# Turning seven groups of normalised inputs by DMA transposes instead of TensorE transposes

**Profile.** One profiled execution on the slowest core, in us unless ns is written; L12 is line 12 of the kernel. 1 busy time (PEld: TensorE's weight loads), 2 busy tenths in 40 slices (PEclk: granted clock), 3 DMA queues, 4 the chain that ended last, 5 costly groups with the idle time before them and its releaser, 6 DMA issues.

```text
span 771.7 us, 15509 instructions
## 1 busy us (share of the span) xinstructions
PE 749.0 (97%) x6726; PEld 665.4 (86%) x6726; DVE 664.5 (86%) x524; ACT 309.8 (40%) x223; POOL 399.5 (52%) x159
## 2 busy tenths in 40 slices
PE   6979999999999999999999999999999999999798
PEld 5868787888888888888888888888888888888687
DVE  6986999898888888898888888988888889888983
ACT  3665344433443244324433343344424432443471
POOL 4224465656546654665556555654566466554430
PEclk8999999999999999999999999999999999999999
DMA  9201120020303021020303002030302002000001
GB/s 310 59 0 28 29 70 1 15 69 1 82 2 83 2 52 31 14 68 0 82 0 82 0 19 62 0 82 0 82 0 56 25 14 69 1 29 2 28 1 42
DMA packets 79587, 30.66 MB, mean 40 GB/s; under 512 B 66496, under 2 KB 79552, under 8 KB 79552
## 3 DMA queue, kind: packets, MB, share of 16 engines
q1 hardware_dynamic: 79552, 30.15, 14.6%
HBM read 25.95 MB, written 4.19 MB: 39 GB/s over the span
## 4 chain that ended last, share of the span: by engine, by line
PE 85%; DVE 10%; DMA 2%; issue 1%; SPq 1%; ACT 0%; DVEq 0%
PE seg_ps L762 38%; PE acc_ps L795 13%; PE acc_ps L797 13%; PE acc_ps L796 13%; DVE group_max L525 4%; PE g_ps L751 2%; DMA edges<-in_adj 2%; DVE score L519 2%; DVE score L543 1%; SPq L252 1%; PE seg_ps L795 1%; PE seg_ps L797 1%; PE seg_ps L796 1%; PE max_ps L778 1%; PE seg_ps L789 1%
## 5 line engine op out<-in xcount | busy, mean ns | idle before, releaser
L311 POOL TENSOR_TENSOR p_lo<-score,p_hi 128x2048 f16<-128x2048 f32 x60 | 245.2, 4087 | 283.7 <-ACT p_hi L418 283.7
L412 ACT ACTIVATE score<-score,log_p_scale,neg_a_norm 128x2048 f32<-128x2048 f32 x64 | 134.0, 2094 | 393.6 <-DVE score L543 393.6
L795 PE MATMUL acc_ps<-v_hi,p_hi 128*128 128x257 f16 x960 | 263.3, 274 | 0.0
L797 PE MATMUL acc_ps<-v_hi,p_lo 128*128 128x257 f16 x960 | 262.2, 273 | 0.0
L796 PE MATMUL acc_ps<-v_lo,p_hi 128*128 128x256 f16 x960 | 261.4, 272 | 0.0
L525 DVE TENSOR_REDUCE group_max<-score 128x256 f32<-128x2048 f32 x64 | 242.8, 3793 | 2.1
L519 DVE COPY_PREDICATED score<-edges,seg_ps 128x1024 f32<-128x1024 uint8 x128 | 167.4, 1310 | 62.8 <-PE seg_ps L762 61.0
L762 PE MATMUL seg_ps<-gT_hi,hT_hi 128*128 128x256 f16 x1024 | 195.9, 273 | 1.9 <-DVE score L519 1.9
L762 PE MATMUL seg_ps<-gT_lo,hT_hi 128*128 128x256 f16 x1024 | 195.7, 273 | 0.0
L762 PE MATMUL seg_ps<-gT_hi,hT_lo 128*128 128x256 f16 x1024 | 195.7, 273 | 0.0
L543 DVE SCALAR_TENSOR_TENSOR score<-max_ps,score 128x2048 f32<-128x2048 f32 x64 | 146.3, 2288 | 5.2 <-PE max_ps L778 3.8
(11 more groups left out here) (89 smaller groups left out, 396.6 us busy)
## 6 DMA issues: line engine op xcount, KB each, us to landing
edges<-in_adj SPq DMA_DIRECT2D x16, 1024.0 KB, 5.9
score<-in_x SPq DMA_DIRECT2D x8, 512.0 KB, 7.6
x_res<-in_x SPq DMA_DIRECT2D x16, 256.0 KB, 5.9
out<-y SPq DMA_DIRECT2D x15, 256.0 KB, 2.2
p_hi<-in_Wq SPq DMA_DIRECT2D x1, 256.0 KB, 3.9
p_hi<-in_Wk SPq DMA_DIRECT2D x1, 256.0 KB, 4.6
p_hi<-in_Wv SPq DMA_DIRECT2D x1, 256.0 KB, 4.8
out<-y SPq DMA_DIRECT2D x2, 128.0 KB, 1.7
```

The costliest lines, as they stand in the source:

```text
L311: pool.tensor_tensor(p_lo[:, chunks, :], score[par][:, chunks, :], p_hi[:, chunks, :], ALU.subtract).then_inc(lo_ready, 1)
L412: act.activation(group, group, ACT.Exp, bias=log_p_scale[:, 0:1], scale=neg_a_norm[:, 0:1]).then_inc(exp_ready, 1)
L795: pe.matmul(sums_ps(b, t)[:, 0:D + 1], p_hi[:, c, tile], v_hi[:, c, 0:D + 1], start=(c == 0), stop=False)
L797: return pe.matmul(sums_ps(b, t)[:, 0:D + 1], p_lo[:, c, tile], v_hi[:, c, 0:D + 1], start=False, stop=(c == CHUNKS - 1))
```

**Timings so far.**

| | before |
|---|---|
| median of 3 runs | 773.58 us (772.36 to 773.74) |
| the profiled execution, its own time | 773.46 us |
| its span in the profile | 771.7 us |
| mean granted TensorE clock | 0.991 |
| TensorE busy | 749.0 us (97%) |
| VectorE busy | 664.5 us (86%) |
| ScalarE busy | 309.8 us (40%) |
| GpSimd busy | 399.5 us (52%) |
| DMA queue q1, share of 16 engines | 14.6% |

**Computes.**

```python
h = jnp.maximum(_layernorm(x, axis=-1), 0.0)
q = h @ Wq.T;  k = h @ Wk.T;  v = h @ Wv.T
mask = adj.T
scores = jnp.where(mask, q @ k.T, -1e30)
attn = jnp.where(mask, jax.nn.softmax(scores, axis=1), 0.0)
out = x + attn @ v
```

**Patch.** Group 0 goes as before. For groups 1 to 7 ScalarE's normalisation applies the ReLU itself, ScalarE copies the group to f16 (`h_hi`), GpSimd subtracts to get `h_lo`, and SP issues one DMA transpose of each, 256 KB, into `hT_hi` and `hT_lo`, whose layout becomes chunk, then feature half. Four buffers for `h_hi` and `h_lo` lie in the upper halves of `p_hi` and `p_lo`. The load of the second block's edges is issued after group 4's transposes.

```diff
-        hT_hi = sb("hT_hi", [P, KC, N], F16)
-        hT_lo = sb("hT_lo", [P, KC, N], F16)
+        hT_hi = sb("hT_hi", [P, CHUNKS, KC, P], F16)
+        hT_lo = sb("hT_lo", [P, CHUNKS, KC, P], F16)
...
+        h_hi = [p_hi[:, 16 + XG * i:16 + XG * (i + 1), :] for i in range(4)]
+        h_lo = [p_lo[:, 16 + XG * i:16 + XG * (i + 1), :] for i in range(4)]
...
+            def turn_h(g):
+                cols = slice(g * XG, (g + 1) * XG)
+                for h, hT, ready in ((h_hi, hT_hi, h_hi_ready), (h_lo, hT_lo, h_lo_ready)):
+                    sp.wait_ge(ready, g)
+                    sp.dma_start_transpose(hT[:, cols, :, :].rearrange("p c k t -> p (c k) t"),
+                                           h[g % 4].rearrange("p c d -> p (c d)")).then_inc(hT_loaded[g - 1], 16)
...
             load_edges(0, 0)
-            stage(0, 0)
+            for g in range(1, XGROUPS):
+                turn_h(g)
+                if g == 4:
+                    stage(0, 0)
...
+            def split_h_lo(g):
+                pool.wait_ge(h_hi_ready, g)
+                if g > 4:
+                    pool.wait_ge(hT_loaded[g - 5], 32)
+                pool.tensor_tensor(h_lo[g % 4], x_in[:, g * XG:(g + 1) * XG, :], h_hi[g % 4],
+                                   ALU.subtract).then_inc(h_lo_ready, 1)
+
+            split_h_lo(1)
+            split_h_lo(2)
             for g in range(XGROUPS):
+                if g + 3 < XGROUPS:
+                    split_h_lo(g + 3)
...
-                    act.activation(x_in[:, c, :], x_in[:, c, :], ACT.Identity, bias=shift_x[:, c:c + 1],
-                                   scale=rstd[:, c:c + 1]).then_inc(xn_ready, 1)
+                    act.activation(x_in[:, c, :], x_in[:, c, :], ACT.Identity if g == 0 else ACT.Relu,
+                                   bias=shift_x[:, c:c + 1],
+                                   scale=rstd[:, c:c + 1]).then_inc(xn_ready if g == 0 else h_ready, 1)
...
+            def split_h_hi(g):
+                act.wait_ge(h_ready, XG * g)
+                if g > 4:
+                    act.wait_ge(hT_loaded[g - 5], 32)
+                act.activation(h_hi[g % 4], x_in[:, g * XG:(g + 1) * XG, :], ACT.Copy).then_inc(h_hi_ready, 1)
...
             for g in range(XGROUPS):
-                if 0 < g < XGROUPS - 1:
-                    group_hT_hi(g + 1)
                 if g in BATCH_AT:
                     batch_std(BATCH_AT[g])
                 if 0 < g < XGROUPS - 2:
                     normalise(g + 2)
+                    split_h_hi(g + 2)
...
-                if 0 < g < XGROUPS - 1:
-                    group_hT_lo(g + 1)
                 mask(0, 0, g)
...
             for g in range(XGROUPS):
-                if g > 0 and g + 1 < XGROUPS:
-                    turn_x(g + 1)
-                pe.wait_ge(hT_ready, g + 1)
+                if g > 0:
+                    pe.wait_ge(hT_loaded[g - 1], 32)
                 wait_reuse(pe, scores_masked, g)
                 scores(0, g)
```

More of the change, by code:

```diff
@@ L173, in attention_layer @@
         xT_ready = sem("xT_ready")
+        h_ready = sem("h_ready")
+        h_hi_ready = sem("h_hi_ready")
+        h_lo_ready = sem("h_lo_ready")
+        hT_loaded = [sem(f"hT_loaded{g}") for g in range(1, XGROUPS)]
         hT_hi_ready = sem("hT_hi_ready")
@@ L344, in _ @@
                 if g == XGROUPS - 2:
-                    pool.wait_ge(xT_ready, XGROUPS)
+                    pool.wait_ge(xT_ready, 1)
+                    pool.wait_ge(h_lo_ready, XGROUPS - 1)
                 if g >= XGROUPS - 2:
@@ L361, in normalise, with hT_hi_of @@
                 for c in range(g * XG + first, g * XG + end):
-                    act.activation(x_in[:, c, :], x_in[:, c, :], ACT.Identity, bias=shift_x[:, c:c + 1],
-                                   scale=rstd[:, c:c + 1]).then_inc(xn_ready, 1)
-            def hT_hi_of(g, k):
-                act.activation(hT_hi[:, k, g * BANK:(g + 1) * BANK], xT_ps[k][:, :],
-                               ACT.Relu).then_inc(hT_hi_ready, 1)
[L369 to L372, removed]
+                    act.activation(x_in[:, c, :], x_in[:, c, :], ACT.Identity if g == 0 else ACT.Relu,
+                                   bias=shift_x[:, c:c + 1],
+                                   scale=rstd[:, c:c + 1]).then_inc(xn_ready if g == 0 else h_ready, 1)
+            def hT_hi_of(k):
+                act.activation(hT_hi[:, 0:XG, k, :], xT_ps[k][:, :].rearrange("p (c t) -> p c t", c=XG),
+                               ACT.Relu).then_inc(hT_hi_ready, 1)
+            def split_h_hi(g):
[3 more added lines that the diff above has]
+                act.activation(h_hi[g % 4], x_in[:, g * XG:(g + 1) * XG, :], ACT.Copy).then_inc(h_hi_ready, 1)
             act.preload_act_table(ACT.Sqrt)
@@ L381, in _ @@
             act.wait_ge(xT_ready, 1)
-            hT_hi_of(0, 0)
+            hT_hi_of(0)
             act.wait_ge(a_total_ready, 1)
@@ L385, in _ @@
                            scale=OPERAND_SCALE ** -2).then_inc(a_norm_ready, 1)
-            hT_hi_of(0, 1)
+            hT_hi_of(1)
             act.wait_ge(inv_a_ready, 1)
@@ L442, in _ @@
             normalise(1, 1)
+            split_h_hi(1)
             act.wait_ge(wvT_ready, 1)
@@ L445, in _ @@
                            ACT.Copy).then_inc(wvT_hi_ready, 1)
-            group_hT_hi(1)
             batch_std(2)
             normalise(2)
+            split_h_hi(2)
             for g in range(XGROUPS):
-                if 0 < g < XGROUPS - 1:
-                    group_hT_hi(g + 1)
                 if g in BATCH_AT:
@@ L496, in batch_rstd, with first_hT_lo @@
                                          ALU.mult, ALU.mult).then_inc(rstd_ready, 1)
-            def group_hT_lo(g):
+            def first_hT_lo():
                 for k in range(KC):
[L500 to L503, removed]
+                    dve.wait_ge(hT_hi_ready, k + 1)
+                    last = dve.scalar_tensor_tensor(hT_lo[:, 0:XG, k, :],
+                                                    xT_ps[k][:, :].rearrange("p (c t) -> p c t", c=XG), 0.0,
+                                                    hT_hi[:, 0:XG, k, :], ALU.max, ALU.subtract)
                 last.then_inc(hT_ready, 1)
@@ L644, in _ @@
             dve.tensor_scalar(neg_a_norm[:, :], a_norm[:, :], -1.0, None, ALU.mult).then_inc(neg_a_ready, 1)
-            group_hT_lo(0)
+            first_hT_lo()
             dve.wait_ge(inv_a_ready, 1)
@@ L662, in _ @@
                               wvT_hi[:, :, :].rearrange("p k d -> p (k d)"), ALU.subtract).then_inc(wv_ready, 1)
-            group_hT_lo(1)
             batch_rstd(2)
@@ L699, in _, with turn_x @@
         def _(pe):
-            def turn_x(g):
-                wait_reuse(pe, hT_ready, g)
+            def turn_x():
                 for c in range(XG):
-                    if g == 0 and c >= ACT_CHUNKS:
+                    if c >= ACT_CHUNKS:
                         pe.wait_ge(xn_rest_ready, 1)
                     else:
-                        pe.wait_ge(xn_ready, c + 1 + (ACT_CHUNKS + (g - 1) * XG if g else 0))
+                        pe.wait_ge(xn_ready, c + 1)
                     for k in range(KC):
                         last = pe.transpose(xT_ps[k][:, c * P:(c + 1) * P],
-                                            x_in[:, g * XG + c, k * P:(k + 1) * P], ident[:, :])
+                                            x_in[:, c, k * P:(k + 1) * P], ident[:, :])
                 last.then_inc(xT_ready, 1)
@@ L724, in _ @@
             last.then_inc(a_ps_ready, 1)
-            turn_x(0)
+            turn_x()
             pe.wait_ge(a_sumsq_ready, 1)
@@ L751, in project_g @@
                         last = pe.matmul(g_ps[:, m * Q:(m + 1) * Q], a[:, k, m * P:(m + 1) * P],
-                                         h[:, k, bass.ds(b * Q, Q)],
+                                         h[:, bass.ds(b * QT, QT), k, :],
                                          start=(i == 0), stop=(i == len(passes) - 1))
@@ L761, in scores @@
                     for i, (h, q, k) in enumerate(passes):
-                        last = pe.matmul(segment_ps(b, s)[:, j * Q:(j + 1) * Q], h[:, k, c * P:(c + 1) * P],
+                        last = pe.matmul(segment_ps(b, s)[:, j * Q:(j + 1) * Q], h[:, c, k, :],
                                          q[:, k, :], start=(i == 0), stop=(i == len(passes) - 1))
@@ L788, in project_v @@
                     for i, (h, w, k) in enumerate(passes):
-                        last = pe.matmul(seg_ps[1][:, j * D:(j + 1) * D], h[:, k, c * P:(c + 1) * P],
+                        last = pe.matmul(seg_ps[1][:, j * D:(j + 1) * D], h[:, c, k, :],
                                          w[:, k, :], start=(i == 0), stop=(i == len(passes) - 1))
@@ L886, in _ @@
             turn_wv()
-            turn_x(1)
             spread_norms()
```

**After the run.** About level: a run takes 0.18% more time than it did.

| | before | after |
|---|---|---|
| median of 20 runs of each | 773.79 us (771.51 to 775.47) | 775.05 us (772.76 to 777.35) |
| ratio after to before | | 1.0018, 95% interval 1.001 to 1.0027 |
| the profiled execution, its own time | 773.46 us | 776.05 us |
| its span in the profile | 771.7 us | 774.2 us |
| TensorE busy | 749.0 us | 745.6 us |

The kernel is slower by 0.18%, 1.3 us between the medians, although TensorE has 3.4 us less work and VectorE 6.7 us less.

The account below looks back on a forecast made before the run. The first block's pass was held by hand-overs among TensorE, VectorE and ScalarE, the rest bound by TensorE. Group 6's scores near 61.5 us instead of 64.3 were to save 3 us at the end: 770.6 us, range 766 to 792.

Parts of the forecast that it names:

- the square root for groups 6 and 7: VectorE's statistics in the first block: at 54.17 us before, said to come about 2 us earlier without hT_lo.
- the subtraction's own 2.06 us: Work added per group on GpSimd, called idle, in the first block; priced by the like-sized v_lo subtraction.
- The sum: Group 6 in the first block: square root, rstd, normalise, split, subtraction, transpose; scores near 61.5 us instead of 64.3.
- the edges that landed at 25.9 us: First block: first transposes queue behind these edges, so group 1 arrives near 29 to 30 us; TensorE wants it at 27.
- the strongest way to slower: First block's transposes run one after another, 14 x 5.9 = 83 us; group 7 near 109 us, kernel about 813 us.
- the stated range: Whole kernel's time: 766 to 792 us, likeliest 770.6 us.

**Why the prediction was wrong.**

**The outcome and its main cause.** The forecast was 770.6 us, 3 us faster; the kernel took 775.05 us and is 0.18% slower (1.001 to 1.0027). The main cause is that the work which was taken from TensorE came back as GpSimd work that blocks VectorE, whose order of work paces this stage (TensorE's waits ahead of the scores of groups 1, 3 and 5, 7.5 us in all, ended with a mask of VectorE): with GpSimd's subtraction left out for two of the seven groups alone (their low halves then hold other numbers), the kernel took 772.90 us, 0.9989 of the kernel before (0.998 to 0.9998). The second cause is TensorE's clock. The turns had filled part of its waits; without them, in the profiled execution, it waits 2.1 us ahead of the scores of group 6, where it had not waited, and runs them with a granted clock of 0.62 instead of 1.00, and it starts the scores of group 3 behind a wait of 2.8 us, at 0.64. With both taken out, the waits filled with idle matmuls and those two subtractions left out, the kernel took 771.31 us, 0.9970 of the kernel before (0.9961 to 0.998): 0.30% of the 0.4% that were forecast. The blocking is the larger of the two: taking it out brings 0.29% without the fills and 0.33% beside them, with intervals that lie apart, and the fills bring 0.15% and 0.19%, with intervals that overlap or touch. The longer hand-over of the last groups, told below, brought 0.26% when it was shortened alone; it was not run together with the other two, so what it adds to them is not shown, nor that it weighs less than the blocking.

**The step that failed.** The prediction let the square root for groups 6 and 7 "come about 2 us earlier without hT_lo". Counted from the `gT_lo` of block 0 it came at 35.7 us in both kernels, so not earlier at all. VectorE did lose four pairs of `hT_lo` ahead of it, 5.1 us. But two of its instructions over 4 elements waited for GpSimd, 2.5 us, so TensorE could start the scores of group 3 only 0.75 us earlier (24.03 us after that `gT_lo` in place of 24.78), and the low clock took this back: they took 4.2 us in place of 3.4. The fourth pair had filled a part of VectorE's wait for these scores, so its removal only made the wait longer, 2.9 us in place of 1.3. The prediction called GpSimd idle and priced only the subtraction's own 2.06 us (measured 2.13); it did not ask what else reads SBUF beside it.

Such a rule is written down: the Trainium skill, "SBUF — State Buffer", section "Who interferes with whom", says that a VectorE instruction with two SBUF inputs contends with a GpSimd instruction that reads SBUF, and that the one that comes later blocks fully. The trace agrees (the squaring reads `rstd0` twice): 0.90 and 1.88 us in place of 0.16, each to the end of the subtraction, and 0.16 again when the subtraction was left out.

**The hand-over.** The sum had group 6's scores near 61.5 us; they started at 64.60. Its terms were right one by one (normalise 2.07, split 1.06, subtraction 2.12, a transpose of 2.8 us in the median), but this one transpose took 4.5 us to land, and the square root ahead of the chain came 1 us later than assumed. The normalisation of group 6 ended 39.3 us after the first block's `gT_lo` in both kernels. From there the hand-over took 7.9 us, where the kernel before had `hT_lo` ready after 3.6 us and came to these scores when TensorE was free. In the profiled executions the scores started 1.2 us later (47.2 us after that `gT_lo` in place of 46.0), and at the low clock they took 1.8 us longer: together the 3.0 us by which the first block's stage grew. Landing in 4.5 us is not the rule: this transpose took 4.5 us in one other trace of a variant, and 2.8 or 2.9 us in five; why is not shown. With GpSimd taken out of the hand-over of groups 6 and 7 the kernel took 773.51 us, 0.9992 (0.9982 to 1.0002), 2.0 us less than the changed kernel. In its trace the wait and the slow clock behind it are gone together, so how the 2.0 us divide between the two stays open.

**The clock.** No term of the sum had it. The same 24 matmuls took 4.46 us in place of 2.62 behind the wait. Filling the waits alone brought the kernel to 774.02 us, 1.0003 (0.9993 to 1.0013): about 1.2 us, at the edge of what the intervals part. In the traced execution the same edit saves 2.9 us of the stage, but that of the changed kernel lies 1.0 us above its median. The clock was lower in the others too: the mean granted clock of an execution averages 0.9886 over 20 executions of the changed kernel, 0.9909 over 23 of the kernel before and 0.9926 over 12 with the waits filled. In which stretches it fell there was not recorded.

**What was read wrongly without harm.** The prediction took the edges that landed at 25.9 us for the first block's and let group 1's transposes queue behind them. They were the second block's, whose load the change issues later; group 1's last transpose was issued at 22.20 us and landed 2.7 us later, and TensorE waited for a mask instead.

**What was right.** The transposes were not slow, and the strongest way to slower, transposes of 5.9 us one after another, did not occur. The measured time lies in the stated range, but the only way to slower that the prediction priced was those transposes: that the range holds it was luck.

**What to carry to other kernels.**

Before work is moved to an idle engine, look at what shares a port with it on the path: a subtraction of 2.1 us on GpSimd cost VectorE up to 1.9 us at an instruction that takes 0.16. Work that fills a wait of TensorE can be free, or even pay for itself, so its busy time is no measure of what its removal brings; ask what clock the next matmuls will run at. Where an in-order engine sets the pace of a stage, price a change by the time at which that engine reaches the instruction that matters, not by the work that is taken from the fullest engine.

**What the runs showed of the hardware that was not expected.**

Fifty-four extra matmuls in TensorE's waits ahead of the loop over the later blocks, none in it, made the kernel take 805.6 us: the instruction fetches rose from 27 to 63 and TensorE stood still for 21.9 us in eight waits between 140 and 700 us. With 128 extra matmuls, 256 instructions with their weight loads, there were 28 fetches and the kernel took 774.0 us. So the number of extra instructions does not decide. One fetch (0.44 MB in 27) holds about 16 KB, and 256 instructions cost one fetch more; that it is the loop's place in these blocks that decides fits both runs, but no other shift was tried. In the changed kernel there was no instruction fetch at all from 300 to 640 us: a loop of some 800 matmuls and as many weight loads stayed in place.

The Trainium skill, "Runtime: NRT & Kernel Launch", section "Instruction fetch mechanics", gives the 16 KiB blocks, which the rows bear out, and says that prefetch is purely sequential and that a taken branch out of a two-page window forces a fetch. Here the measurement decides: this loop of about 1600 instructions ran without a fetch in the changed kernel, and was fetched again only in the kernels with 54 extra matmuls. The same section gives TensorE a memory of 2048 instructions, into which such a loop would fit.

A DMA transpose of 256 KB landed 2.7 to 2.8 us after its issue as a rule, with SP's queue busy for 1.23 us of them. Beside the load of 1 MB of edges one took 6.4 us, and one took 4.5 us with no such load beside it.
